# Attention heads weighed two at a time in column tiles of TensorE, with the sums of the exponentials as products of their own

## The chip, the cores and the metric

One core of a Trainium2 chip. The metric is the device time of one launch in microseconds (us), median of three runs. The engines are called by the names of the profile: PE (TensorE, the matrix products; PEld is its loading of weights), DVE (VectorE), ACT (ScalarE), POOL (GpSimd) and SP (SyncE, which issues the DMAs). Each engine works through its own queue in order; they wait for each other by semaphores.

## What is computed

x and the context are 4 x 512 x 512 (batch, channels, positions). A layer norm over the last axis, cross attention with 8 heads of 64 channels (keys and values are both the context), a residual, then a second norm and a mixture of experts. Cut to what matters here:

```python
q = layernorm(x); k = v = ctx                   # (4, 8 heads, 64 channels, 512 positions)
attn = einsum('bhdq,bhdk->bhqk', q, k)
attn = softmax(s_b * attn)                      # s_b depends on the batch alone
out  = einsum('bhqk,bhdk->bhdq', attn, v)       # divided by the sum over k
x = x + out
x = x + ffn(layernorm(x))                       # 8 experts of which 2 are taken, and a shared one
```

The norms run over 512 positions of each channel row: the 128 rows of two heads are one tile of x.

## The kernel before

There are 32 heads, weighed one by one, and 16 pairs of heads; a pair makes one 128 x 512 tile of the residual stream `x1`. Each engine has an ordered program in which `step(i, p)` is head p (0 or 1) of pair i; the steps of pairs 4 to 13 stand in a hardware loop. What an engine does in a step is for different heads, as the work is pipelined:

* PE, `step`: `scores_high` of the next head into the four banks `ps_s`; `max_scores(i + 1, p, 0)`, the scores of two of the four query blocks of the head two steps ahead, into `ps_max`; `scores_low` of the next head; the first chunk of `weigh_values`; `max_scores(i + 1, p, 1)`; the other three chunks; `spread_row`, which turns the maxima of a head into a row. `weigh_values` multiplies, for each of four chunks of 128 keys, the weights `[values | ones]` (64 columns each) with the exponentials `probs` (128 x 512, f32), so that one half of `ps_o[p]` receives the numerator and the other half the sum of the exponentials, 64 times over. An f32 product of 512 columns is two MATMUL records.
* DVE, `step`: `turn_sums` (a 64 x 512 transpose of the sums), `take_max` (half 0), `head_stats` (mean and variance of a head's x rows, two operations), `take_max` (half 1); then, for p = 0, `normalize` of the pair before (reciprocal, transpose, product); for p = 1, `tile_stats` (statistics of a finished tile of x1), `tile_turn` (a transpose of x_hat's blocks, which came through DMAs) and `values` (two transposes).
* ACT, `step`: `numerators` (copy out of `ps_o`), `exponents` (two operations), `highs` of a later head (k rounded, then `q_hi` with the scale of the statistics, then a copy of k), `max_row`, and `tile_norm` or `tile_copy`. `highs` waits in its middle for `rstd_made`; `max_row` stands behind it.
* POOL, `pair`: `queries` for two heads (with the three operations of `inverse_sigma` at the head of each: add, power -1/2, product), `add_attention`, `tile_sigma` (again `inverse_sigma`).
* SP: loads of x and of the context for each head, stores and block loads of x_hat.

A round runs through all engines: `take_max` half 0, `head_stats` on DVE; `inverse_sigma` on POOL; `q_hi`, the copy of k and `max_row` on ACT; `max_scores` half 0 on PE, which waits for `row_made`; the next `take_max`. Steps 2 and 3 of the pairs also hold the splitting of the shared expert's weights (`weights_high` on ACT, `weights_low` on DVE).

After the last step the experts' program begins: on PE the gate's products `logits(0)`, `logits(1)` (column tiles of 32 columns, L1554), one third of a shared group (`up`), then `turn_tile` of the last two tiles (x_hat transposed by PE) and the rest of the gate. DVE's head there finishes the last tiles (`add_last`, `tile_stats`). The routing and nearly all of the experts' work wait for the last tile.

Of the kernel before, what the change touches and what calls it, by code (L numbers as in the profile page):

```python
# [34 lines left out]
P = 128  # L35
# [57 lines left out]
def attention_block(nc, ctx, block, sem, dims, dram, keep):  # L93
# [26 lines left out]
    v_t = [sb(f"v_t{p}", [P, KC, 3, DH]) for p in range(2)]  # L120
    probs = [sb(f"probs{p}", [P, KC, L]) for p in range(2)]
    numer = sb("numer", [P, L])
    sums_t = sb("sums_t", [P, L])
    recip_col = sb("recip_col", [P, L // 32])
# [10 lines left out]
    rstd = [sb(f"rstd{p}", [P, 2]) for p in range(2)]  # L135
# [13 lines left out]
    ps_o = [ctx.enter_context(nc.psum_tensor(f"ps_o{p}", [P, L], F32)) for p in range(2)]  # L149
# [15 lines left out]
    rstd_step = sem("rstd_step")  # L165
    rstd_made = sem("rstd_made")
# [15 lines left out]
    sums_turned = sem("sums_turned")  # L182
    recip_made = sem("recip_made")
# [31 lines left out]
    def _(sp):  # L215
# [55 lines left out]
        for i in range(4, 6):  # L271
            load(i, i % 2)
            store(i - 4, i % 2, i % 2)
        with sp.Fori(1, (NT - 4) // 2) as k:

            for b in range(2):
                load(k * 2 + (4 + b), b)
                store(k * 2 + b, b, b)

        for t in range(NT - 4, NT - 2):  # L280
            store(t, t % 2, t % 2)
        for t, b in ((NT - 2, 2), (NT - 1, 0)):
# [5 lines left out]
    def _(pool):  # L288
# [17 lines left out]

        def queries(i, p, calls):

            pool.wait_ge(stats_made, 2 * i + p + 1)
            pool.sem_inc(pool_passed, 1)  # L310
            inverse_sigma(rstd_made, calls, mv[p], rstd[p])

            pool.wait_ge(rstd_made, 2 * i + p + 1)
# [5 lines left out]
            nc.gpsimd.tensor_scalar(q_f[:, :], xd[p][0:DH, :], rstd[p][0:DH, 0:1], rstd[p][0:DH, 1:2], ALU.mult,  # L319
                                    ALU.add).then_inc(qf_made, 1)  # L320
# [26 lines left out]
        def pair(i, calls):  # L347

            later = within(i, 0, 3)
            if later:  # L350
                queries(i + 1, 1, calls)
            if isinstance(i, int) and i == 1:
                pool.wait_ge(x1_landed, 32)
            if not isinstance(i, int) or 1 <= i < NT - 1:
                add_attention(i - 1)
            if within(i, 0, 4):
                queries(i + 2, 0, calls + 1)
            if not isinstance(i, int) or i >= 1:
                tile_sigma(i - 1, calls + 2 if within(i, 0, 4) else calls + 1 if later else calls)
# [3 lines left out]
        with pool.Fori(2, NT - 2) as i:  # L363
            pair(i, i * 3 + 2)
        calls = (NT - 2) * 3 + 2
        pair(NT - 2, calls)
        pair(NT - 1, calls + 2)
# [1337 lines left out]
```

## Time and profile before

| what | value |
|---|---|
| median of three runs | 675.17 us (674.95 to 675.64) |
| the profiled execution | 675.98 us, its span 674.2 us |
| mean granted clock of TensorE | 0.991 |
| PE busy | 641.6 us, 95% |
| DVE busy | 567.4 us, 84% |
| ACT busy | 398.9 us, 59% |
| POOL busy | 294.1 us, 44% |
| attention | about 0 to 253 us of the span |
| steady part of it | 104.39 to 232.69 us, nine pairs |

Busy shares are of the whole span. A matmul's record holds its way through the array, so records of consecutive matmuls overlap, and a busy PE isn't PE at its limit; the distance between starts says more. A line such as L509 is line 509 of the kernel. In a timeline, a row has its start, its duration, the engine, the line, what it writes and reads, and in brackets the time that the engine sat idle before it and what released it.

### The profile page before, as it was taken

To read this page: it belongs to the slowest core of one execution; us is meant where nothing else is said; L and a number is where in the kernel's file an instruction comes from. 1 tells how busy PE (TensorE), PEld (TensorE's weight loads), DVE (VectorE), ACT (ScalarE), POOL (GpSimd) and SP (SyncE) were. 2 spreads that over 40 slices of the span, in tenths; PEclk is the share of its full clock that TensorE was granted. 3 is DMA by queue.
4 is the path that set the end of the run, shared out by engine and by line. 5 is a ranking of instruction groups with operands and counts; after the bars stand their busy time and mean duration, and the time that the engine had idled before them with its cause. 6 is when DMAs were issued, how large, how long until landed. Compare 5 with 4: busy or idle time off the path is not lost.

```text
span 674.2 us, 13281 instructions
## 1 busy us (share of the span) xinstructions
PE 641.6 (95%) x3676; PEld 527.4 (78%) x3676; DVE 567.4 (84%) x923; ACT 398.9 (59%) x589; POOL 294.1 (44%) x408
## 2 busy tenths in 40 slices
PE   2799889999999998999999999999999999999997
PEld 1466556656666656998989999999999999999996
DVE  5378989999999985696799899899899899895897
ACT  4578868878878874323555655655665665663320
POOL 5367888778878732003224324423424423312000
PEclk9999999999999998899999999999999999999999
DMA  6467334444344411033799999999999999963892
GB/s 206 137 194 225 110 118 136 125 130 138 111 142 125 135 47 48 1 127 122 216 265 299 307 290 282 304 302 280 295 298 282 302 295 299 293 219 112 302 369 96
DMA packets 88542, 136.29 MB, mean 202 GB/s; under 512 B 10840, under 2 KB 48728, under 8 KB 88512
## 3 DMA queue, kind: packets, MB, share of 16 engines
q1 hardware_dynamic: 81152, 111.79, 54.3%
q0 software_dynamic: 7360, 24.12, 10.6%
q8 instruction: 15, 0.25, 0.1%
q14 instruction: 15, 0.12, 0.1%
HBM read 99.70 MB, written 20.97 MB: 179 GB/s over the span
## 4 chain that ended last, share of the span: by engine, by line
PE 60%; DVE 3%; ACT 1%; issue 1%; POOL 1%; POOLq 0%; ACTq 0%; DVEq 0%
PE ps_h L1519 13%; PE ps_h L1520 12%; PE ps_h L1521 12%; PE ps_y L1539 6%; PE ps_y L1540 6%; PE ps_y L1541 6%; PE ps_o L671 1%; PE ps_r L1564 1%; PE ps_r L1597 1%; DVE g_f L1199 0%; PE ps_max L627 0%; PE ps_s L647 0%; DVE g_lo L1208 0%; DVE xt L50 0%; PE ps_s L655 0%
## 5 line engine op out<-in xcount | busy, mean ns | idle before, releaser
L1519 PE MATMUL ps_h<-x_hi,w_hi 128*128 128x256 f32 x744 | 210.8, 283 | 0.4 <-DVE g_f L1199 0.4
L1520 PE MATMUL ps_h<-x_lo,w_hi 128*128 128x256 f32 x744 | 210.2, 283 | 0.0
L1521 PE MATMUL ps_h<-x_hi,w_lo 128*128 128x256 f32 x744 | 209.4, 281 | 0.0
L1519 PEld LDWEIGHTS ps_h<-x_hi,w_hi 128*128 128x128 f32 x744 | 134.5, 181 | 4.8 <-issue 3.1
L1520 PEld LDWEIGHTS ps_h<-x_lo,w_hi 128*128 128x128 f32 x744 | 134.3, 180 | 1.4
L1521 PEld LDWEIGHTS ps_h<-x_hi,w_lo 128*128 128x128 f32 x744 | 135.1, 182 | 0.0
L671 PE MATMUL ps_o<-probs,v_t 128*128 128x512 f32 x256 | 119.9, 592 | 0.0
L999 POOL DMA_INDIRECT ys<-y_sb,slots_out x46 | 51.7, 1123 | 106.2 <-ACT y_sb L1110 97.2
L509 DVE TENSOR_REDUCE qmax<-ps_max 128x2 fp32r<-128x1024 f32 x64 | 78.3, 1223 | 17.1 <-PE ps_max L627 15.3
L86 DVE TENSOR_TENSOR w_lo<-w_f,w_hi 128x1408 fp32r<-128x1408 f32 x50 | 80.0, 1639 | 1.3 <-ACT w_hi L75 1.3
L671 PEld LDWEIGHTS ps_o<-probs,v_t 128*128 128x128 f32 x256 | 48.7, 190 | 36.2 <-issue 31.7
L1539 PE MATMUL ps_y<-w_hi,g_hi 128*128 128x512 f32 x186 | 74.1, 398 | 1.0 <-DVE g_lo L1208 0.9
L395 ACT ACTIVATE probs<-ps_s,s_pair 128x1024 f32<-128x1024 f32 x64 | 67.8, 1110 | 11.1 <-PE ps_s L655 8.1
L627 PE MATMUL ps_max<-k_hl,q_hi 128*128 128x512 f32 x128 | 52.0, 489 | 22.8 <-POOL k_hl L315 9.0
L1540 PE MATMUL ps_y<-w_lo,g_hi 128*128 128x512 f32 x186 | 73.2, 394 | 0.0
L1541 PE MATMUL ps_y<-w_hi,g_lo 128*128 128x512 f32 x186 | 73.0, 393 | 0.0
L1110 ACT ACTIVATE y_sb<-ps_y 128x512 f32<-128x512 f32 x46 | 27.5, 599 | 70.1 <-PE ps_y L1541 70.1
L75 ACT ACTIVATE w_hi<-w_f 128x1408 fp32r<-128x1408 f32 x50 | 66.8, 1373 | 1.8 <-DMA w_f<-in_L_ffn_w_dram 1.5
L1069 ACT ACTIVATE x_hi<-xt 128x512 fp32r<-128x512 f32 x60 | 37.1, 633 | 47.0 <-DVE xt L50 47.0
L627 PEld LDWEIGHTS ps_max<-k_hl,q_hi 128*128 128x128 f32 x128 | 22.6, 198 | 47.0 <-issue 32.0
L989 POOL DMA_INDIRECT x_rows<-xn,slots_in x46 | 47.1, 1025 | 26.9 <-POOL slots_in L985 18.7
L1208 DVE TENSOR_TENSOR g_lo<-g_f,g_hi 128x256 fp32r<-128x256 f32 (+1 forms) x93 | 39.5, 424 | 11.1 <-ACT g_hi L1077 8.7
(155 smaller groups left out, 1130.5 us busy)
## 6 DMA issues: line engine op xcount, KB each, us to landing
w_f<-in_L_ffn_w_dram SPq DMA_DIRECT2D x46, 704.0 KB, 4.4
w_f<-in_L_ffn_w_dram SPq DMA_DIRECT2D x23, 512.0 KB, 4.8
xt<-x_rows SPq DMA_DIRECT2D x176, 64.0 KB
xd<-in_x_dram SPq DMA_DIRECT2D x64, 128.0 KB, 2.6
kd<-in_ctx_dram SPq DMA_DIRECT2D x64, 128.0 KB, 2.7
w_f<-in_L_ffn_w_dram SPq DMA_DIRECT2D x23, 192.0 KB, 5.8
k_rows<-in_ctx_dram SPq DMA_DIRECT2D x64, 64.0 KB, 2.0
x<-in_x_dram SPq DMA_DIRECT2D x2, 2048.0 KB, 10.7
```

What stands on the lines that cost most here:

```text
L75: nc.scalar.activation(hi[:, :, :], f[:, :, :], ACT.Copy).then_inc(made, 1)
L86: eng.tensor_tensor(lo[:, :, :], f[:, :, :], hi[:, :, :].bitcast(F32), ALU.subtract).then_inc(made, 1)
L395: nc.scalar.activation(probs[p][:, c, :], ps_s[:, c, :], ACT.Exp, scale=s_pair[:, bass.ts(i, 1)]).then_inc(exp_done, 1)
L509: nc.vector.tensor_reduce(qmax[p][:, 2 * half:2 * half + 2], ps_max[:, :, :], AX.X, ALU.max).then_inc(max_taken, 1)
L627: last = nc.tensor.matmul(ps_max[:, j, :], q_hi[p][:, bass.ts(2 * half + j, P)], k_hl[p][:, :], start=True, stop=True)
L671: last = nc.tensor.matmul(ps_o[p][:, :], v_t[b][:, c, p:p + 2, :], probs[p][:, c, :], start=c == 0, stop=c == KC - 1)
L1519: nc.tensor.matmul(acc, hi[:, c, cols], x_hi[b][:, c, :], start=c == 0, stop=False)
L1520: nc.tensor.matmul(acc, hi[:, c, cols], x_lo[b][:, c, :], start=False, stop=False)
L1521: last = nc.tensor.matmul(acc, lo[:, c, cols], x_hi[b][:, c, :], start=False, stop=c == KC - 1)
L1539: nc.tensor.matmul(ps_y[j][:, :], g_hi[0:r, m, tokens], hi[0:r, m, :], start=m == 0, stop=False)
L1540: nc.tensor.matmul(ps_y[j][:, :], g_hi[0:r, m, tokens], lo[0:r, m, :], start=False, stop=False)
L1541: last = nc.tensor.matmul(ps_y[j][:, :], g_lo[0:r, m, tokens], hi[0:r, m, :], start=False, stop=m == MH - 1)
```

## The change

Two heads are weighed side by side: the weights of head 0 lie in array columns 0 to 63, those of head 1 in 64 to 127, and both write into one `ps_o`. The column of ones leaves the weights. The sums are products with 32 columns of ones, four column tiles for two heads and two chunks (`sum_up`), accumulated over two halves; DVE turns the 128 x 512 result once, PE adds the two part sums of each head with `half_sum` (`add_halves`), and DVE takes the reciprocal from `ps_d` (`invert`). The exponentials of two pairs are kept, in `xt`'s last columns and `x_rows` and in two tiles. `numerators` is one copy for a pair.

The statistics of a pair are taken from the tile of `x1` (`pair_stats`), in the steps with p = 1, two pairs ahead; POOL's `pair_sigma` makes the scales of both heads at once and moves them between partition halves with two copies. `values`, `tile_stats` and `tile_turn` move to the steps with p = 0; `turn_sums`, `invert`, `normalize` stand in those with p = 1. Tile work follows one pair later. The last three tiles, before two, are turned by PE.

```diff
@@ POOL
+        def pair_sigma(i, calls):
+            pool.wait_ge(stats_made, i + 3)
+            nc.gpsimd.tensor_scalar(var_e[:, :], mv[0][:, 1:2], EPS, None, ALU.add).then_inc(rstd_step, 1)
...
+            nc.gpsimd.tensor_tensor(rstd[:, 0:4:2], var_e[:, :].to_broadcast([P, 2]),
+                                    minus_half[:, :].to_broadcast([P, 2]), ALU.pow).then_inc(rstd_step, 1)
...
+            nc.gpsimd.tensor_scalar(rstd[:, 1:4:2], mv[0][:, 0:1].to_broadcast([P, 2]), rstd[:, 0:1], -1.0, ALU.mult,
+                                    ALU.mult).then_inc(rstd_both, 1)
+            pool.wait_ge(rstd_both, i - 1)
+            pool.sem_inc(pool_passed, 1)
+            nc.gpsimd.tensor_copy(rstd[DH:P, 0:2], rstd[0:DH, 0:2]).then_inc(rstd_made, 1)
+            nc.gpsimd.tensor_copy(rstd[0:DH, 2:4], rstd[DH:P, 2:4]).then_inc(rstd_made, 1)
         def queries(i, p, calls):
-            pool.wait_ge(stats_made, 2 * i + p + 1)
-            inverse_sigma(rstd_made, calls, mv[p], rstd[p])
...
+                if p == 0:
+                    pair_sigma(i, calls)
+                pool.wait_ge(rstd_made, 2 * i + 2)
@@ POOL, pair: order
             if within(i, 0, 3):
                 queries(i + 1, 1, calls)
+            if not isinstance(i, int) or i >= 2:
+                tile_sigma(i - 2, calls)
+            if within(i, 0, 4):
+                queries(i + 2, 0, calls)
             if not isinstance(i, int) or 1 <= i < NT - 1:
                 add_attention(i - 1)
-            if within(i, 0, 4):
-                queries(i + 2, 0, calls + 1)
-            if not isinstance(i, int) or i >= 1:
-                tile_sigma(i - 1, ...)
@@ ACT, step
-            if within(i, p, -1):
-                numerators(*((i - 1, 1) if p == 0 else (i, 0)))
+            if p and within(i, p, -3):
+                numerators(i - 1)
@@ DVE
+        def pair_stats(i):
+            dve.wait_ge(rstd_made, 2 * i)
+            nc.vector.bn_stats(stats[0][:, :], x1[:, i, :]).then_inc(stats_raw, 1)
+            dve.wait_ge(stats_raw, i + 3)
+            nc.vector.bn_aggr(mv[0][:, :], stats[0][:, :]).then_inc(stats_made, 1)
+        def turn_sums(i):
+            dve.wait_ge(pv_done, i + 1)
+            nc.vector.transpose(sums_t[:, :], ps_d[:, :]).then_inc(sums_turned, 1)
+        def invert(i):
+            dve.wait_ge(sums_added, i + 1)
+            nc.vector.reciprocal(recip_col[:, :], ps_d[:, 0:L // 32]).then_inc(recip_made, 1)
@@ DVE, step
-            if within(i, p, -1):
-                turn_sums(*((i - 1, 1) if p == 0 else (i, 0)))
+            if p and within(i, p, -3):
+                turn_sums(i - 1)
             if within(i, p, 2):
                 take_max(i + 1, p, 0)
             if within(i, p, 3):
-                head_stats(*((i + 1, 1) if p == 0 else (i + 2, 0)))
+                if p:
+                    pair_stats(i + 2)
...
+            if p and within(i, p, -3):
+                invert(i - 1)
             if within(i, p, 2):
                 take_max(i + 1, p, 1)
-            if p == 0 and within(i, p, -1):
+            if p and within(i, p, -3):
                 normalize(i - 1)
-            if p and within(i, p, -2):
-                tile_stats(i - 1)
-            if p and within(i, p, -7):
-                tile_turn(i - 3, 1 - b)
-            if p and within(i, p, 1):
-                values(i + 1, 1 - b, turns + b)
+            if p == 0 and within(i, p, -2):
+                values(i, b, turns)
+            if p == 0 and within(i, p, -4):
+                tile_stats(i - 2)
+            if p == 0 and within(i, p, -8):
+                tile_turn(i - 4, b)
@@ PE
+        def weigh_values(i, b, c):
...
+            for p in range(2):
+                nc.tensor.matmul(ps_o[head_rows[p], :], v_t[b][:, c, p, :], probs[b][p][:, c, :], start=c == 0,
+                                 stop=c == KC - 1)
+        def add_halves(i):
+            pe.wait_ge(sums_turned, i + 1)
+            nc.tensor.matmul(ps_d[:, 0:L // 32], half_sum[:, :], sums_t[:, 0:L:32], start=True,
+                             stop=True).then_inc(sums_added, 1)
+        def sum_up(i, b, half):
...
+            for p in range(2):
+                for j in range(2):
+                    at = (2 * p + j) * 32
+                    last = nc.tensor.matmul(ps_d[at:at + 32, :], ones_f[:, 0:32], probs[b][p][:, 2 * half + j, :],
+                                            start=half == 0, stop=half == 1)
@@ PE, step
+            weighed = (i, b) if p else (i - 1, 1 - b)
             if within(i, p, 1):
                 scores_low(*following)
-            weigh_values(i, p, b, [0])
+            if p and within(i, p, -3):
+                add_halves(i - 1)
+            if some:
+                weigh_values(*weighed, 2 * (1 - p))
             if within(i, p, 2):
                 max_scores(i + 1, p, 1)
-            weigh_values(i, p, b, [1, 2, 3])
+            if some:
+                weigh_values(*weighed, 2 * (1 - p) + 1)
+                sum_up(*weighed, 1 - p)
@@ PE, after the last step
+        for c in range(2, KC):
+            weigh_values(NT - 1, 1, c)
+        sum_up(NT - 1, 1, 1)
@@ DVE, head of the experts
+        head["turn_sums"](NT - 2)
+        head["invert"](NT - 2)
+        head["normalize"](NT - 2)
         head["add_last"](NT - 2)
         split_x(-NA, -NA % 2)
+        head["tile_stats"](NT - 2)
         head["tile_turn"](NT - 4, 0)
-        head["turn_sums"](NT - 1, 0)
-        head["tile_stats"](NT - 2)
-        head["turn_sums"](NT - 1, 1)
+        head["turn_sums"](NT - 1)
+        head["invert"](NT - 1)
@@ PE, head of the experts
+        turn_tile(0, 2)
         logits(0)
+        keep["pe"]["add_halves"](NT - 1)
         logits(1)
         up(-NA, -NA % 2, [0])
-        turn_tile(0, 2)
+        turn_tile(1, 1)
         logits(2)
-        turn_tile(1, 0)
+        turn_tile(2, 0)
```

## Rows read from the trace of the kernel before

**Rows 1.** Nine pairs: length; busy PE, PEld, DVE, ACT, POOL; clock; DMA share, GB/s.
```profile
104.39:232.69 128.30, 124.35 (x434) 79.46 (x434) 119.44 (x163) 104.81 (x145) 101.89 (x145) 1.00 0.43 129
```

**Rows 2.** Who waited for whom from 105 to 232 us: total, times, longest.
```profile
ACT q_hi L380 <- POOL rstd L304: 18.7, 18, 1.2
```

**Rows 3.** Timeline, a step with p = 1: all of DVE's order from the second maximum.
```profile
139.85 1.22 DVE L509 TENSOR_REDUCE qmax<-ps_max 128x2 fp32r<-128x1024 f32 x1 [0.20 <-PE ps_max L627]
...
142.11 1.23 DVE L509 TENSOR_REDUCE qmax<-ps_max 128x2 fp32r<-128x1024 f32 x1
...
143.25 0.69 DVE L549 BATCH_NORM_STATS2 stats<-x 128x6 f32 x1
...
144.27 1.17 DVE L50 STREAM_TRANSPOSE x_turned<-x_blocks 128x512 f32<-128x512 f32 x1
...
145.33 1.11 DVE L503 STREAM_TRANSPOSE v_t<-k_rows 128x256 f32<-128x256 f32 x2
...
146.47 0.71 DVE L518 STREAM_TRANSPOSE sums_t<-ps_o 64x512 f32<-64x512 f32 x1
...
147.21 1.22 DVE L509 TENSOR_REDUCE qmax<-ps_max 128x2 fp32r<-128x1024 f32 x1
```

**Rows 4.** Timeline, the step with p = 0 behind it: the round through all engines.
```profile
149.19 0.18 DVE L495 BATCH_NORM_AGGREGATE mv<-stats 128x2 f32<-128x6 f32 x1 [0.16 <-DVE stats L490]
149.38 1.22 DVE L509 TENSOR_REDUCE qmax<-ps_max 128x2 fp32r<-128x1024 f32 x1
...
149.88 0.22 POOL L299 TENSOR_SCALAR var_e<-mv 128x1 f32<-128x1 f32 x1 [0.18 <-issue]
...
150.96 0.26 POOL L304 TENSOR_SCALAR rstd<-mv,rstd 128x1 f32<-128x1 f32 x1 [0.20 <-POOL rstd L301]
151.26 0.81 ACT L380 ACTIVATE q_hi<-xd,rstd 128x512 fp32r<-128x512 f32 x1 [0.86 <-POOL rstd L304]
151.31 1.28 POOL L315 TENSOR_TENSOR k_hl<-kd,k_hl 64x512 fp32r<-64x512 f32 x1
...
151.54 1.59 DVE L534 TENSOR_TENSOR attn<-numer,recip 128x512 f32<-128x512 f32 x1
...
154.09 1.23 DVE L509 TENSOR_REDUCE qmax<-ps_max 128x2 fp32r<-128x1024 f32 x1 [0.21 <-PE ps_max L627]
```

**Rows 5.** Timeline of PE: the last two weighings, two gate products in four column tiles, full-width work.
```profile
246.43 7.03 PE L671 MATMUL ps_o<-probs,v_t 128*128 128x512 f32 x16
...
253.39 1.92 PE L1554 MATMUL ps_l<-xt,gate_t 128*32 128x512 f32 x16
...
255.25 0.39 PE L1519 MATMUL ps_h<-x_hi,w_hi 128*128 128x256 f32 x1
```

**Rows 6.** Timeline of DVE: the first maximum in steps (0,1), (1,0), (5,0), (14,0), (14,1), in this order.
```profile
36.78 1.23 DVE L509 TENSOR_REDUCE qmax<-ps_max 128x2 fp32r<-128x1024 f32 x1 [1.10 <-PE ps_max L627]
...
43.45 1.23 DVE L509 TENSOR_REDUCE qmax<-ps_max 128x2 fp32r<-128x1024 f32 x1 [1.12 <-PE ps_max L627]
...
104.39 1.23 DVE L509 TENSOR_REDUCE qmax<-ps_max 128x2 fp32r<-128x1024 f32 x1 [0.16 <-PE ps_max L627]
...
232.69 1.23 DVE L509 TENSOR_REDUCE qmax<-ps_max 128x2 fp32r<-128x1024 f32 x1
...
239.50 1.22 DVE L509 TENSOR_REDUCE qmax<-ps_max 128x2 fp32r<-128x1024 f32 x1 [0.21 <-PE ps_max L627]
```

**Rows 7.** The page, costliest groups: splitting of weights on DVE.
```profile
L86 DVE TENSOR_TENSOR w_lo<-w_f,w_hi 128x1408 fp32r<-128x1408 f32 x50 | 80.0, 1639 | 1.3 <-ACT w_hi L75 1.3
```

**Rows 8.** Timeline of the end: last scores, DVE's finish of the last tile, its turning by PE.
```profile
245.50 1.10 PE L655 MATMUL ps_s<-q_lo,k_h 96*128 96x512 f32 x4
...
253.87 0.71 DVE L518 STREAM_TRANSPOSE sums_t<-ps_o 64x512 f32<-64x512 f32 x1
...
258.02 0.18 DVE L552 BATCH_NORM_AGGREGATE mv<-stats 128x2 f32<-128x6 f32 x1 [0.16 <-DVE stats L549]
...
261.42 0.75 PE L1572 MATMUL ps_y<-ident,x_hat 128*128 128x128 f32 x4 [1.56 <-ACT x_hat L413]
```

More of the change, by code:

```diff
@@ L134, in attention_block @@
     mv = [sb(f"mv{p}", [P, 2]) for p in range(2)]
-    rstd = [sb(f"rstd{p}", [P, 2]) for p in range(2)]
+    rstd = sb("rstd", [P, 4])
     var_e = sb("var_e", [P, 1])
@@ L270, in _ @@
             load_part(sp, weights, n, w, w_landed[n])
-        for i in range(4, 6):
-            load(i, i % 2)
-            store(i - 4, i % 2, i % 2)
+        load(4, 0)
+        load(5, 1)
+        store(0, 0, 0)
         with sp.Fori(1, (NT - 4) // 2) as k:
@@ L347, in pair @@
         def pair(i, calls):
-            later = within(i, 0, 3)
-            if later:
+            if within(i, 0, 3):
                 queries(i + 1, 1, calls)
+                if isinstance(i, int) and i == 0:
+                    calls += 1
+            if not isinstance(i, int) or i >= 2:
+                tile_sigma(i - 2, calls)
+                calls += 1
+            if within(i, 0, 4):
+                queries(i + 2, 0, calls)
             if isinstance(i, int) and i == 1:
@@ L363, in _ @@
         with pool.Fori(2, NT - 2) as i:
-            pair(i, i * 3 + 2)
-        calls = (NT - 2) * 3 + 2
+            pair(i, i * 2 + 2)
+        calls = (NT - 2) * 2 + 2
         pair(NT - 2, calls)
-        pair(NT - 1, calls + 2)
-        tile_sigma(NT - 1, calls + 3)
+        pair(NT - 1, calls + 1)
+        for t in range(2):
+            tile_sigma(NT - 2 + t, calls + 2 + t)
     @block.scalar
@@ L377, in highs @@
             nc.scalar.activation(k_hl[p][:, :], kd[p][:, :], ACT.Copy).then_inc(khi_made, 1)
-            act.wait_ge(rstd_made, 2 * i + p + 1)
+            if isinstance(i, int) and i < 2:
+                act.wait_ge(rstd_made, 2 * i + p + 1)
+            else:
+                act.wait_ge(rstd_made, 2 * i + 2)
             act.wait_ge(x_landed[p], 32 * (i + 1))
-            nc.scalar.activation(q_hi[p][:, :], xd[p][:, :], ACT.Identity, scale=rstd[p][:, 0:1],
-                                 bias=rstd[p][:, 1:2]).then_inc(qhi_made, 1)
+            nc.scalar.activation(q_hi[p][:, :], xd[p][:, :], ACT.Identity, scale=rstd[:, 2 * p:2 * p + 1],
+                                 bias=rstd[:, 2 * p + 1:2 * p + 2]).then_inc(qhi_made, 1)
             nc.scalar.activation(k_h1[p][0:DH, :], kd[p][0:DH, :], ACT.Copy).then_inc(kh1_made, 1)
@@ L448, in _ @@
         act.wait_ge(scale_made, 1)
-        exponents(0, 0)
+        exponents(0, 0, 0)
         highs(1, 0)
@@ L471, in _ @@
         nc.vector.memset(ones_f[:, :], 1.0)
-        nc.vector.memset(gate_t[:, :, :], 0.0)
-        for b in range(2):
-            last = nc.vector.memset(v_t[b][:, :, 1, :], 1.0)
-        last.then_inc(consts_made, 1)
+        nc.vector.memset(gate_t[:, :, :], 0.0).then_inc(consts_made, 1)
         dve.wait_ge(consts_made, 2)
@@ L485, in _ @@
         nc.vector.tensor_reduce(gate_sum[:, :], ident[:, :].rearrange("p (c e) -> p e c", c=KC)[:, 0:E, :], AX.X, ALU.add)
+        halves = ident[:, :].rearrange("p (a b c) -> p a b c", a=2, b=2)
+        for b in range(2):
+            nc.vector.tensor_tensor(half_sum[:, :].rearrange("p (a b c) -> p a b c", a=2, b=2)[:, :, b, :],
+                                    halves[:, :, 0, :], halves[:, :, 1, :], ALU.add)
         nc.vector.tensor_scalar(neg_ident[:, :], ident[:, :], -1.0, None, ALU.mult).then_inc(consts_made, 1)
@@ L1487, in _ @@
         nc.vector.memset(ones_b[:, :], 1.0).then_inc(S["consts_set"], 1)
-        head["tile_turn"](NT - 3, 1)
         dve.wait_ge(first["q_low"], NH)
@@ L1568, in turn_tile @@
         def turn_tile(n, b):
-            pe.wait_ge(first["x_hat"], NT - 1 + n)
+            pe.wait_ge(first["x_hat"], NT - 2 + n)
             for c in range(KC):
-                last = nc.tensor.transpose(ps_y[n][:, bass.ts(c, P)], x_hat[b][:, c:L:KC], ident[:, :])
+                last = nc.tensor.transpose(turned_at[n][:, bass.ts(c, P)], x_hat[b][:, c:L:KC], ident[:, :])
             last.then_inc(S["tile_turned"], 1)
```

171 lines of the change are left out of this document (93 added, 78 removed).

## The prediction, made before the changed kernel ran

> **What bounds the kernel now.** I read the page's 40 slices first: PE is nearly full everywhere, so PE seems to be the bound. Then I took the attention's steady stretch alone, by busy time of each engine [rows 1]: in 128.3 us, which are nine pairs or 14.26 us a pair, PE is busy 124.35 and DVE 119.44. These two shares don't tell which one sets the pace, as PE's records overlap. So I read the timeline of one pair, each engine by itself, and asked at every start whether the engine had been free or had waited.
>
> In the step with p = 1 DVE has no gap worth the name: from the first maximum at 139.85 to the next first maximum at 147.21 it is 7.36 us of one operation after another [rows 3]. In the step with p = 0 (147.21 to 154.09, 6.88 us) DVE waits, and what it waits for is a round through four engines: maximum, statistics, end of the aggregate at 149.19 + 0.18; POOL's three small operations from 149.88 to 151.22; q_hi at 151.26, which had waited 0.86 us for them; then the copy of k, the row of maxima, PE's `max_scores`, and the maximum at 154.09 [rows 3, 4]. ACT's wait for POOL's rstd is there in every step: 18 times, 18.7 us together [rows 2]. So the pair is 7.36 + 6.88 = 14.24 us, bounded by DVE's queue in one step and by the latency of this round in the other. PE has room: steps of 6.67 us are seen early, where DVE has less to do (36.78 to 43.45) [rows 6].
>
> **PE's part.** A weighing is 4 f32 products, 8 records. The gate's products show what column tiles do: two groups of four products in four tiles, 16 records too, take 1.92 us where 16 records of the weighing take 7.03 [rows 5]. If four run at once, 7.03 = 16 r + w and 1.92 = 4 r + w give r = 0.43 us a record and w = 0.2 us for the way through the array, a weighing is 3.42 us. Four products of 32 columns run in the time of one. So `sum_up` costs 0.86 us a step. For two tiles of 64 columns there is no row. If they run together, two chunks of both heads cost 1.71 us a step; one after the other, 3.42. I take the first, as the gate's tiles are the same form with another width, and keep the second as a rival. A switch between full width and tiles costs at most the distance from the gate's flow end (253.39 + 1.71 = 255.10) to the next full-width record at 255.25, 0.15 us [rows 5], and at the least nothing; there are four a step (into and out of the tiles around `max_scores`, between 64 and 32 columns, and out). I take 0.1 each. PE's step then is 6.67 - 3.42 + 1.71 + 0.86 + 0.4 = 6.2 us. PE gives 0.4 to 0.5 us a step, but PE isn't what is late.
>
> The trace's gate row agrees with four tiles at work at once. The Trainium skill ("TensorEngine Tiling (Array Packing)", Key Properties) says that a change of the tiling mode drains the engine. If each of the four changes cost the whole way through, 0.2 us, the step would be 6.6 us, still shorter than the round below; only the first two lie in DVE's way, where they would add 0.2 us a pair to what I take.
>
> **DVE's part, steps with p = 0.** From the first maximum B to the second DVE now does nothing: the statistics that filled this gap are gone. But the second maximum can't come sooner, since PE puts one chunk and the second `max_scores` before it: the distance was 142.11 - 139.85 = 2.26 and 149.38 - 147.21 = 2.17 us [rows 3, 4]. With two switches in the way I take 2.4. Behind it stand, as in the old p = 1 step, values, tile_stats, tile_turn, and then the sums' transpose of the next step: 147.21 - 142.11 = 5.10 us [rows 3]. The transpose is now 128 rows instead of 64, same 512 columns, and I price it the same 0.72 (a transpose of x's blocks, also 128x512, is 1.06, so at most 0.3 more). Sum 7.5 us (7.3 to 7.8).
>
> **The round, steps with p = 1.** The removed statistics operation saves DVE 1.0 us a pair, the second transpose of sums 0.7, but the round remains: `pair_stats` stands behind the first maximum A, POOL and then q_hi wait for it, and `max_row` stands behind q_hi. From the old 6.88 us: POOL took up the aggregate 149.88 - 149.37 = 0.51 us late because `tile_sigma` was still in its queue; that one is now done earlier (its statistics are made in the p = 0 step), so 0.3 goes and 0.2 of signalling stays. Added are a wait for the product and two copies between partition halves. A dependent next operation of POOL starts 0.35 after the start of the product (150.96 to 151.31) instead of the product's end at 0.26 [rows 4]; each small operation lasts about 0.22 to 0.26, and the second copy starts 0.1 to 0.25 after the first. The scales come 0.35 + 0.15 + 0.25 - 0.26 = 0.5 us later (0.3 to 0.8). The power of two columns instead of one is priced alike; at the most it doubles its excess over a plain small operation, +0.35. Nothing else moves: 6.88 - 0.3 + 0.5 = 7.07 us (6.7 to 7.5). DVE alone would need less here: 2.5 to the second maximum with `invert`, then 1.14, 0.74 and 1.6 (151.54, 1.59) [rows 3, 4], 5.95 us; it idles 1.1 us. What queues behind the new waits: `add_halves` waits on PE for DVE's transpose, and behind it stand a chunk and the second `max_scores`; it falls within the 2.5. Behind POOL's new wait stand `queries` of the same head, whose first product is ready 1.3 us later and so before the row of maxima, and `add_attention`, whose result is wanted by tile_stats a step later.
>
> So a pair is 7.5 + 7.07 = 14.55 us against 14.26. The pace is set by DVE in the one step and by the round in the other, as before, but all of DVE's long work has been put in the step that had none of the round's slack.
>
> **The sum over the attention**, from first maximum to first maximum [rows 6]. Step (0,1): 6.67 before, 7.07 with the round: +0.4. From (1,0) to (5,0), 60.94 us before: (1,0) has neither tile work nor round and is at PE's 6.3; (1,1) 7.07; (2,0) without tile_turn 6.44; (2,1) is DVE's 5.95 and a split of weights 1.64 [rows 7], 7.6; (3,0) 6.44 + 1.64 = 8.1; (3,1) 5.95 + 1.85 = 7.8; (4,0) 7.5; (4,1) 7.07; in all 57.9, and 0.5 for the spread of the split on DVE beside POOL: -2.6. Nine steady pairs, 128.3 before: 9 x 14.55 = 131.0, +2.7. Step (14,0), 239.50 - 232.69 = 6.81 before, no second `queries` round but all of DVE's work: 7.5, +0.7. (14,1) alike. Attention until the last scores: +1.2 us.
>
> **The end.** Before, 15.9 us lie between the last `scores_low` (245.50) and the turning of the last tile by PE (261.42) [rows 8]; PE weighs two heads in it, 6.9 us, DVE takes the last sums at 253.87, 8.4 us after. Now PE has one and a half pairs to weigh there: chunks and half sum of pair 14 (2.6 + switches 0.3), then `add_halves(14)`, which waits for DVE (values, tile_stats, tile_turn stand before the transpose: about 1.0 us), then all of pair 15 (5.1 + 0.6): 1.05 + 2.9 + 1.0 + 5.7 = 10.7 us. DVE has in the same time transpose, reciprocal, transpose, product and sum of tile 14, split_x, tile_stats and tile_turn(12), about 7 us from 4.25, so the last sums' transpose starts 11.2 us after the scores. From there: transpose 0.72, `add_halves` with its semaphores 0.45, and then as before, reciprocal to the aggregate's end and on to 261.42; that way was 261.42 - 253.87 = 7.55 us. Sum 11.2 + 0.45 + 7.55 = 19.2 us, +3.3 (1.5 to 4.5). PE has `up` and the gate to do meanwhile, as before, so none of it is hidden by more work: the same work is merely done in a longer gap. The third tile on PE is 0.6 us there and takes a DVE transpose of 1.1 us and its DMAs away, both beside the path: 0. The experts' part is unchanged.
>
> +1.2 + 3.3 = +4.5 us. The profiled execution of 675.98 us (span 674.2, 1.8 around it) would be 680.5; its median stands 0.8 below it at 675.17, so I forecast **679.6 us**. Its own range, by the ends above (-0.4 and +0.6 a pair over 11 pairs, -1.8 and +1.2 at the end), is 674 to 686.
>
> **The rivals.** (a) The small costs are nothing: switches free, second copy beside the first, POOL clear. Then steps are 7.28 and 6.65 us, 13.9 a pair: 9 x -0.33 = -3.0, another -4.5 before and behind the steady stretch, +2.5 at the end: about 670 to 672 us, **faster**. For it: every row above that stands for such a cost is an upper bound. Against it: the gate row shows 0.15 us. (b) The round isn't there: if q_hi finds its scale made, a pair is DVE's queue alone, 7.5 + 5.95 = 13.45 us, 1.1 less than forecast over 12 pairs: 666 us. For it: the change takes half of all statistics away, and 18 waits go down to 9. Against it: the statistics still come in the same step as their use. (c) Two tiles of 64 columns don't run together. PE's step is 7.9, a pair 15.8: (15.8 - 14.26) x 9 + 6 before and behind, + 3.3 and six chunks more of 0.86 at the end: 703 us. It decides as soon as a chunk of both heads takes over 1.7 us. (d) The power of two columns and the copies cost their highest value, +0.65 a pair: 684 to 686 us.
>
> **How the numbers follow.** 0.2% is 1.35 us, about what a measurement of this kernel can tell from no change. Chances: forecast with its own range without the lower part 0.50; (a) and what lies between it and the forecast 0.30; (b) 0.06; (c) 0.07; (d) 0.07. Of the 0.30, 0.18 is faster by over 0.2%, 0.12 within. Faster 0.24, same 0.12, slower 0.64. The range: 670 takes in (a), 686 (d); left out are (b), (c) and some of the edges: 670 to 686.
>
> **What would show it.** In the changed trace: a pair of first maxima 14.5 us apart; in p = 0 steps DVE without a gap from the second maximum to the next first one, in p = 1 steps an idle of about 1.1 us before the first maximum; ACT's wait for POOL's copies near 1.5 us once a pair; `sum_up` as four records at once; PE idle over 10% of the attention. The forecast is wrong if the pair is under 14.2 us, which a short way from the aggregate to the second copy (under 1.6 us) or a second maximum 2.1 us after the first would do, or if the last tile is turned less than 17 us after the last scores.

## The result and the profile after

The changed kernel takes 689.88 us (median of four runs, 686.7 to 690.62) against 675.4 us before: a ratio of 1.0196, interval 1.0174 to 1.0217, slower by some 14 us. The forecast was slower, 679.6 us, range 670 to 686: the sign held, the size was a third of what came, and the time lies outside the range.

| | before | after |
|---|---|---|
| profiled execution, us | 675.98 | 690.62 |
| its span, us | 674.2 | 688.9 |
| PE busy | 95% | 93% |
| DVE busy, us | 567.4 | 532.3 |
| nine steady pairs, us | 128.3 | 138.0 |

DVE has 35 us less to do, as meant. The nine steady pairs show that the time isn't bought with it. Busy time by engine in that stretch of the changed kernel (columns as in [rows 1]):

```profile
108.95:246.98 138.03, 123.26 (x595) 63.37 (x595) 96.27 (x135) 98.37 (x135) 98.47 (x136) 1.00 0.39 119
```

Against [rows 1], DVE fell from 119.4 to 96.3 us busy, and the stretch grew by 9.7 us. No engine is full over the stretch. Who waited for whom in the changed kernel from 112 to 240 us (total, times, longest):

```profile
DVE qmax L550 <- PE ps_max L676: 35.8, 17, 2.9
ACT q_hi L413 <- POOL rstd L328: 21.5, 8, 2.8
...
PE ps_max L676 <- ACT q_lo L419: 10.6, 8, 1.3
```

ACT's wait for POOL's scales [rows 2] is there half as often and longer in all: 8 times 2.7 us instead of 18 times 1.04. DVE now waits over 2 us a maximum for PE, PE 1.3 us for the row of maxima. So in the steps with p = 1 a latency sets the pace: the round of [rows 4], once a pair. The timeline of such a step in the changed kernel, and of the step with p = 0 behind it:

```profile
147.35 1.17 DVE L550 TENSOR_REDUCE qmax<-ps_max 128x2 fp32r<-128x1024 f32 x1
...
147.79 1.08 PE L718 MATMUL ps_o<-probs,v_t 128*64 128x512 f32 x4
...
148.46 0.66 DVE L533 BATCH_NORM_STATS2 stats<-x 128x6 f32 x1
...
149.27 0.18 DVE L536 BATCH_NORM_AGGREGATE mv<-stats 128x2 f32<-128x6 f32 x1 [0.15 <-DVE stats L533]
...
149.65 0.22 POOL L316 TENSOR_SCALAR var_e<-mv 128x1 f32<-128x1 f32 x1 [1.16 <-DVE mv L536]
150.05 0.72 POOL L319 TENSOR_TENSOR rstd<-var_e,minus_half 128x2 f32<-128x2 f32 x1 [0.18 <-POOL var_e L316]
...
150.47 1.06 PE L737 MATMUL ps_d<-probs,ones_f 128*32 128x512 f32 x8
...
150.99 0.26 POOL L323 TENSOR_SCALAR rstd<-mv,rstd 128x2 f32<-128x2 f32 x1 [0.21 <-POOL rstd L319]
151.41 0.18 POOL L327 COPY rstd<-rstd 64x2 f32<-64x2 f32 x1 [0.17 <-POOL rstd L323]
151.45 0.69 DVE L578 TENSOR_TENSOR attn<-numer,recip 128x512 f32<-128x512 f32 x1
...
151.65 0.53 POOL L328 COPY rstd<-rstd 64x2 f32<-64x2 f32 x1
...
152.22 0.81 ACT L413 ACTIVATE q_hi<-xd,rstd 128x512 fp32r<-128x512 f32 x1 [2.78 <-POOL rstd L328]
...
153.58 0.58 ACT L419 ACTIVATE q_lo<-ps_max 1x512 fp32r<-1x512 f32 x1
...
154.31 0.70 PE L676 MATMUL ps_max<-k_hl,q_hi 128*128 128x512 f32 x2 [1.32 <-ACT q_lo L419]
...
155.05 1.23 DVE L550 TENSOR_REDUCE qmax<-ps_max 128x2 fp32r<-128x1024 f32 x1 [2.91 <-PE ps_max L676]
...
156.89 0.73 PE L676 MATMUL ps_max<-k_hl,q_hi 128*128 128x512 f32 x2
...
157.66 1.22 DVE L550 TENSOR_REDUCE qmax<-ps_max 128x2 fp32r<-128x1024 f32 x1 [1.39 <-PE ps_max L676]
...
162.56 1.17 DVE L550 TENSOR_REDUCE qmax<-ps_max 128x2 fp32r<-128x1024 f32 x1
```

The reader is to see three things. The step is 155.05 - 147.35 = 7.70 us, 0.63 more than forecast, and the step behind it (p = 0) 7.51; from its second maximum at 157.66 on DVE has no gap, so this step is DVE's queue, as forecast. From q_hi to the next maximum it is 2.83 us, as before to the hundredth [rows 4]. From the aggregate's end (149.45) to q_hi it is 2.77 us, where 2.1 had been put down.

**Where the 14.7 us of span are**, from first maximum to first maximum in both profiled executions [rows 6, 8]:

| stretch | before | after | difference | forecast |
|---|---|---|---|---|
| to step (0,1) | 36.78 | 35.96 | -0.8 | 0 |
| (0,1) | 6.67 | 9.11 | +2.4 | +0.4 |
| (1,0) to (5,0) | 60.94 | 63.88 | +2.9 | -2.6 |
| nine steady pairs | 128.30 | 138.03 | +9.7 | +2.7 |
| (14,0) | 6.81 | 7.45 | +0.6 | +0.7 |
| (14,1) to the last scores | 6.00 | 5.48 | -0.5 | 0 |
| last scores to the last tile's turning | 15.92 | 19.64 | +3.7 | +3.3 |
| behind it | 412.8 | 409.4 | -3.4 | 0 |

Two more things show in the early stretch. The profile's row of the granted clock in 40 slices, the kernel after:

```profile
PEclk9989989999999999999999999999999999999999
```

In two places of the attention's first 100 us TensorE was granted less than its full clock, where the kernel before has none. By busy time in windows (columns as before) both stretches, at half the clock (1.2 GHz), in the kernel after:

```profile
34.80:41.60 6.80, 6.80 (x16) 2.83 (x16) 2.88 (x4) 3.30 (x4) 3.62 (x8) 0.51 0.36 107
...
89.00:97.00 8.00, 6.57 (x16) 2.82 (x16) 1.86 (x2) 5.11 (x8) 5.36 (x6) 0.57 0.38 123
```

Around the start of the second one stands this, from the timeline of the kernel after in step (3,1):

```profile
85.85 1.87 POOL L323 TENSOR_SCALAR rstd<-mv,rstd 128x2 f32<-128x2 f32 x1 [0.21 <-POOL rstd L319]
85.85 1.22 DVE L89 TENSOR_TENSOR w_lo<-w_f,w_hi 128x1024 fp32r<-128x1024 f32 x1
86.98 0.68 DVE L90 TENSOR_TENSOR w_lo<-w_f,w_hi 96x512 fp32r<-96x512 f32 x1
...
88.34 0.81 ACT L413 ACTIVATE q_hi<-xd,rstd 128x512 fp32r<-128x512 f32 x1 [4.47 <-POOL rstd L328]
...
90.43 1.19 PE L676 MATMUL ps_max<-k_hl,q_hi 128*128 128x512 f32 x2 [3.65 <-ACT q_lo L419]
```

POOL's product took 1.87 us instead of 0.26 and ended when DVE's split of the weights did; PE stood still for 3.65 us and then ran its products at 1.2 GHz, 1.19 instead of 0.70 us for two. Steps (3,1) and (4,0) are 10.53 and 9.57 us apart, 15.3 was forecast for both.

The -3.4 us behind the last tile is the same thing with the other sign: before, TensorE's clock stood at 0.66 of full over 260 to 275 us of the span, where the gate and a shared group run; after, it stood at 0.89 over the 16.2 us that answer to it. From the last turning to the first `down` it is 19.83 us before and 16.18 after. The traces of the experiments below agree: all that lies behind the last turning takes 409.2 to 409.6 us where 3.4 us of this place are at half clock and 410.5 to 411.5 where 6.8 are; the kernel before had 10.2 and took 412.8. Why the clock fell for longer before is open; no run shows it to be a gain of the change.

### The profile page after: what moved, and what is told of

Same layout as the page of the kernel before. It is cut to its first block, busy times and chain, and to the rows that moved or that the text cites. A ratio compares the mean times of both kernels' runs of the same rounds, so it can differ in the third digit from the quotient of the medians.

```text
span 688.9 us, 13712 instructions
## 1 busy us (share of the span) xinstructions
PE 642.1 (93%) x3968; PEld 498.7 (72%) x3968; DVE 532.3 (77%) x878; ACT 387.5 (56%) x573; POOL 297.6 (43%) x394
## 4 chain that ended last, share of the span: by engine, by line
PE 56%; DVE 5%; issue 2%; ACT 1%; POOL 0%; DVEq 0%; ACTq 0%; POOLq 0%
PE ps_h L1601 12%; PE ps_h L1602 11%; PE ps_h L1603 11%; PE ps_y L1621 6%; PE ps_y L1622 6%; PE ps_y L1623 6%; PE ps_o L718 1%; DVE x L1465 1%; DVE g_f L1279 1%; PE ps_d L737 1%; DVE x L1310 1%; PE ps_r L1679 0%; PE ps_r L1646 0%; DVE g_lo L1288 0%; DVE x_lo L1266 0%
## 5 line engine op out<-in xcount | busy, mean ns | idle before, releaser
L1603 PEld LDWEIGHTS ps_h<-x_hi,w_lo 128*128 128x128 f32 x744 | 134.8, 181 | 0.0
L676 PE MATMUL ps_max<-k_hl,q_hi 128*128 128x512 f32 x128 | 49.3, 469 | 31.7 <-ACT q_lo L419 18.4
L1067 POOL DMA_INDIRECT x_rows<-xn,slots_in x46 | 48.8, 1062 | 26.6 <-POOL slots_in L1063 19.6
L342 POOL TENSOR_TENSOR k_hl<-kd,k_hl 64x512 fp32r<-64x512 f32 x32 | 41.9, 1310 | 17.6 <-ACT k_hl L407 14.6
L50 DVE STREAM_TRANSPOSE xt<-xt 128x512 f32<-128x512 f32 x44 | 47.2, 1127 | 0.0
L413 ACT ACTIVATE q_hi<-xd,rstd 128x512 fp32r<-128x512 f32 x32 | 26.0, 812 | 36.7 <-POOL rstd L328 35.4
```

Of the source, the lines that this page charges most:

```text
L676: last = nc.tensor.matmul(ps_max[:, j, :], q_hi[p][:, bass.ts(2 * half + j, P)], k_hl[p][:, :], start=True, stop=True)
L1067: nc.gpsimd.indirect_dma_start(x_rows[:, 2 * p + j, :], None, xn, bass.IndirectOffsetOnAxis(ap=slots_in[p][:, j:j + 1], axis=0)).then_inc( ...
L1603: last = nc.tensor.matmul(acc, lo[:, c, cols], x_hi[b][:, c, :], start=False, stop=c == KC - 1)
```

## Experiments

The theory: the p = 1 step is set by the round maximum, statistics, POOL's five small operations, q_hi, row of maxima, maximum. The rival: PE's part sets it, by changes of tiling and by `add_halves`. All times are medians; ratios are to the kernel before on the same chip; step lengths are from first maximum to first maximum in the profile.

**Statistics half a pair earlier.**
```diff
-                if p:
-                    pair_stats(i + 2)
-                elif isinstance(i, int) and i == 0:
-                    head_stats(1, 1)
+                if isinstance(i, int) and i == 0:
+                    pair_stats(2) if p else head_stats(1, 1)
+                elif p == 0 and within(i, p, 4):
+                    pair_stats(i + 2)
```


> pair_stats moves from the steps with p = 1 to those with p = 0, for the same pair, so that its scales are made half a pair before q_hi asks for them. Theory 1 (the round statistics, POOL, q_hi, row of maxima sets the p = 1 step at 7.70 us): that step falls to 6.1 to 6.6 us, q_hi's wait for POOL goes from 2.7 us to under 1, the pair from 15.3 to about 14.0 us, the cold stretch of the TensorE clock near 90 us goes: 670 to 676 us in all. Theory 2 (PE's changes of tiling and add_halves set it): the pair stays at 15.3 us, 688 to 691 us.

674.13 us, ratio 0.9993 (0.9973 to 1.0013). The p = 1 step went from 7.70 to 6.28 and 6.53 us in turn, p = 0 stayed at 7.5 to 7.7, the nine pairs took 126.15 us (102.89 to 229.04). One routine of DVE (two small operations), moved by one step, gives back all 15 us: 11.9 in the nine pairs, 3.7 in (1,1) and (3,1) to (4,1). PE's work and its tiles are untouched by it, so the rival falls. (0,1) came to 7.80 instead of 9.11 us too, but the edit doesn't touch that step: its half clock was gone. The clock's stretch near 90 us became shorter (3.4 us instead of 6.8) but did not go, against the expectation.

**Without POOL's two copies.**
```diff
-                                    ALU.mult).then_inc(rstd_both, 1)
-            pool.wait_ge(rstd_both, i - 1)
-            pool.sem_inc(pool_passed, 1)
-            nc.gpsimd.tensor_copy(rstd[DH:P, 0:2], rstd[0:DH, 0:2]).then_inc(rstd_made, 1)
-            nc.gpsimd.tensor_copy(rstd[0:DH, 2:4], rstd[DH:P, 2:4]).then_inc(rstd_made, 1)
+                                    ALU.mult).then_inc(rstd_made, 2)
```


> POOL's two copies between partition halves and the wait ahead of them are left out (each half then uses its own statistics without the move, so the scales of the heads are not those of the reference). Theory 1: q_hi starts 0.9 us earlier in each of 13 rounds, the p = 1 step falls from 7.70 to about 6.8 us, 678 us in all. Theory 2: no change, 690 us.

675.49 us, ratio 1.0014 (0.9990 to 1.0037), a little more than expected. The timeline of this kernel, from the product to q_hi and to the next maximum:

```profile
155.63 0.26 POOL L323 TENSOR_SCALAR rstd<-mv,rstd 128x2 f32<-128x2 f32 x1 [0.21 <-POOL rstd L319]
...
155.93 0.82 ACT L409 ACTIVATE q_hi<-xd,rstd 128x512 fp32r<-128x512 f32 x1 [1.64 <-POOL rstd L323]
...
158.76 1.23 DVE L546 TENSOR_REDUCE qmax<-ps_max 128x2 fp32r<-128x1024 f32 x1 [0.87 <-PE ps_max L672]
```

q_hi starts 0.30 us after the product's start instead of 1.23 (152.22 - 150.99), and the p = 1 step is 6.76 us: 0.94 less for 0.93 taken out. The link is one to one. Two copies of 64 x 2 numbers cost this kernel 14 us: 8.5 in the steady pairs (129.5 us), and 3.7 in (3,1) and (4,0), where the half-clock stretch is gone too (8.88 and 7.50 us). (0,1) took 7.21 us, of which the missing copies explain 0.6 against the 7.80 of the run before; the other 1.3 are again the half clock.

**A quarter of DVE's product.**
```diff
-            nc.vector.tensor_tensor(attn[:, :], numer[:, :], recip[:, :], ALU.mult).then_inc(attn_made, 1)
+            n = L if isinstance(i, int) else L // 4
+            nc.vector.tensor_tensor(attn[:, 0:n], numer[:, 0:n], recip[:, 0:n], ALU.mult).then_inc(attn_made, 1)
```


> In the loop's pairs DVE's product attn = numer * recip covers 128 of 512 columns (the rest of the attention output is not renewed). It stands beside POOL's second copy, which took 0.53 us where the first took 0.18. If DVE's product holds POOL's copy back, the copy falls to about 0.2 us and the p = 1 step by 0.3 us, 686 us in all. If the copy is long for a reason of its own, it stays at 0.53 and the time at 690 us, as DVE has idle time behind the product.

684.93 us, ratio 1.0158 (1.0113 to 1.0202). Its timeline:

```profile
148.38 0.18 POOL L327 COPY rstd<-rstd 64x2 f32<-64x2 f32 x1 [0.17 <-POOL rstd L323]
148.41 0.29 DVE L579 TENSOR_TENSOR attn<-numer,recip 128x128 f32<-128x128 f32 x1
...
148.62 0.18 POOL L328 COPY rstd<-rstd 64x2 f32<-64x2 f32 x1
148.83 0.82 ACT L413 ACTIVATE q_hi<-xd,rstd 128x512 fp32r<-128x512 f32 x1 [2.42 <-POOL rstd L328]
```

The second copy is back at 0.18 us, the p = 1 step at 7.35 and the nine pairs at 134.8 us. That is 3.2 of the 5 us; another 1.3 are (0,1), where the program is that of the changed kernel and only the clock differs. Of the changed kernel the trace has this on the line of the second copy (durations in ns: least, median, longest; first and last start):

```profile
L328 POOL COPY rstd<-rstd x14: 182/532/538, 40.7 to 243.6; 64x2 f32<-64x2 f32 x14
```

With a quarter of the product the same three numbers are 181, 181 and 182. In the first timeline above the copy ends at 152.18, DVE's product at 152.14. So DVE's product of two SBUF tiles holds back POOL's copy until it is over, though DVE has idle time to run it in. By the Trainium skill (“SBUF — State Buffer”, section "Who interferes with whom") a DVE instruction with two inputs in SBUF contends with a GpSimd instruction that reads SBUF, as the two share a read interface that one of them holds at a time; by that rule, the trace agrees.

**Statistics per head again, all else as changed.** The edit puts `head_stats` and `inverse_sigma` of the kernel before back into both steps, in place of `pair_stats` and `pair_sigma`.

> The statistics go back to one per head, in both steps, with POOL's three small operations for each and no copies; column tiles, sums and the new order of the tile work stay. Theory 1: the p = 1 step is the round of the kernel before, about 6.9 to 7.0 us, the p = 0 step stays at 7.6 (DVE's queue), the pair is 14.6 us, 680 to 682 us in all: the column tiles alone gain nothing. Theory 2: the pair stays over 15 us. If statistics per head load DVE or POOL so that they cost more than they save: over 685 us.

681.91 us, ratio 1.0111 (1.0066 to 1.0155). The p = 1 steps are 6.8 and 7.0 us, p = 0 7.5 and 7.7, nine pairs 130.16 us against 128.30 before. So the first half of the change (column tiles, sums by PE, work moved between the steps) costs about 7 us by itself, and statistics per pair another 8. Against the kernel before, the trace has 3.7 more at the end of the attention, 1.9 in the nine pairs, 1.5 in (1,0) to (5,0) and 2.4 in (0,1), where a half-clock stretch stood again; 3.7 come back at the start and behind the last turning.

**The last split of weights moved behind (14,0).**
```diff
-            if i >= 2:
-                weights_low(2 * i - 4)
+            if i == 2:
+                weights_low(0)
...
         step(NT - 2, 0, 0, NT // 2 - 1)
+        weights_low(2)
```


> The changed kernel with the last split of the shared expert's weights on DVE (two products of SBUF tiles, 1.2 and 0.7 us) moved from behind step (3,1) to behind (14,0). In the changed kernel it stands beside POOL's pair_sigma: one of its operations took 1.87 us there instead of 0.26, q_hi waited 4.5 us, PE was idle 3.65 us and its clock fell to half. Theory: DVE's product of SBUF tiles holds POOL back. Then the first maxima of (3,1) to (4,1), 10.5 + 9.6 us apart now, come 7.7 + 7.7 apart, there is no stretch at half clock near 90 us, and (14,0) gets 0.5 to 1.5 us longer: 686 us in all. Rival: the early part is slow for its DMAs (weights, x1): the two steps stay within 1 us of 20 us, 690 us in all.

689.49 us, ratio 1.0197 (1.0149 to 1.0245): the time didn't move. The first half of the expectation held in part: steps (3,1) and (4,0) fell from 10.53 and 9.57 to 8.57 and 8.91 us, and POOL's product was 0.26 us there. But (3,1) had q_hi still waiting 2.87 us, because the split before it holds back POOL's `q_f` (1.99 us) and all behind it in its queue; 3.4 us at half clock stayed. Steps (1,0) to (5,0) came to 61.25 us instead of 63.88. (The start, which the edit doesn't touch, took 1.3 us less as well.) Against these 2.6 us (14,0) became 1.85 us longer, 9.30 instead of 7.45, and the end behind the last tile's turning 1.6, since TensorE stood at half clock for 6.8 us there instead of 3.4. The collision is real; moving the split to a full queue gives most of the gain back, and more half clock took the rest.

**Early statistics, and POOL's scales ahead of `tile_sigma`.**
```diff
+            if within(i, 0, 4):
+                queries(i + 2, 0, calls)
+                calls += 1
             if not isinstance(i, int) or i >= 2:
                 tile_sigma(i - 2, calls)
-                calls += 1
-            if within(i, 0, 4):
-                queries(i + 2, 0, calls)
```


> As the run with the statistics half a pair earlier (674 us), and POOL makes the pair's scales before tile_sigma. There q_hi still waited 1.4 us once a pair, with tile_sigma ahead of pair_sigma in POOL's queue. If that order is what is left of the round: q_hi's wait under 0.4 us, the p = 1 step from 6.4 to 6.1 us, 670 us in all. If PE and the row of maxima set the p = 1 step by now: no change, 674 us.

668.85 us, ratio 0.9905 (0.9873 to 0.9938). The same kernel a second time:

> The kernel with early statistics and POOL's scales first, once more with more rounds: 669 us, 0.8 to 1.2% under the kernel before, if the earlier interval (0.987 to 0.994) was not luck with the clock's cold stretches.

670.74 us, 0.9937 (0.9913 to 0.9962). This version beats both kernels, by 3.9 and 6.6 us against the one before and by 19 to 21 against the changed one. The p = 1 step is 6.15 us, nine pairs 124.28 us (the second time 6.2 and 6.4 in turn, 124.86). Against the early statistics alone that is 1.3 to 1.9 us; the traces don't show where the rest of the 3.4 to 5.3 us between the medians lies. q_hi's wait fell to 0.3 us in the step shown here, at most 0.7:

```profile
140.85 0.18 POOL L328 COPY rstd<-rstd 64x2 f32<-64x2 f32 x1
...
141.07 0.81 ACT L413 ACTIVATE q_hi<-xd,rstd 128x512 fp32r<-128x512 f32 x1 [0.30 <-POOL rstd L328]
...
143.21 0.59 ACT L419 ACTIVATE q_lo<-ps_max 1x512 fp32r<-1x512 f32 x1 [0.80 <-PE ps_max L684]
```

Now the row of maxima waits for PE, not for its own queue.

**The same with the late split, and with `values` back in the p = 1 steps.**

> The two edits before together: early statistics, POOL's scales first, the last split of weights late. If the collision costs the same here: another 3 us less than the run without the late split, 667 us in all. If the early scales already cover it, no difference to that run.

675.28 us, ratio 0.9994 (0.9974 to 1.0014): 6 us worse, not 3 better. DVE's queue is the bound in (14,0), so the split made this step 10.23 us instead of 7.44; `add_halves` kept PE waiting 2.73 us, and it went on at half clock, 8.4 instead of 5.5 us from (14,1) to the last scores. At the early place the edit did what was meant: (3,1) and (4,0) fell from 7.55 and 7.96 to 6.94 and 7.48 us, no half clock is left near 90 us, and (5,0) begins 2.35 us sooner. The timeline at (14,0):

```profile
233.16 2.09 POOL L350 TENSOR_TENSOR q_lo<-q_f,q_hi 64x512 fp32r<-64x512 f32 x1 [0.15 <-POOL q_f L346]
...
234.05 1.75 DVE L90 TENSOR_TENSOR w_lo<-w_f,w_hi 96x512 fp32r<-96x512 f32 x1
...
236.48 0.39 PE L725 MATMUL ps_d<-sums_t,half_sum 128*128 128x16 f32 x1 [2.73 <-DVE sums_t L558]
```

> As the last one, and values (two DVE transposes, 1.14 us) goes back from the p = 0 steps to the end of the p = 1 steps. Theory (the p = 0 step of 7.6 us is DVE's queue, the p = 1 step has DVE idle): p = 0 falls to 6.5 us, p = 1 stays at 6.1 to 6.3, the pair is 12.7 us, 655 us in all. Rival (PE's order and its tile switches set the p = 0 step): p = 0 stays over 7.2 us and the time within 3 us of the run before.

672.56 us, ratio 0.9964 (0.9935 to 0.9993), 2.7 us less than the run before it. In the traces this isn't in the steady pairs (0.2 us) but in (14,0), 8.85 instead of 10.23, and from (14,1) to the last scores, 7.0 instead of 8.4. The edit:

```diff
-            if p == 0 and within(i, p, -2):
-                values(i, b, turns)
+            if p and within(i, p, 1):
+                values(i + 1, 1 - b, turns + b)
```

Both steps are 6.9 us now: p = 0 fell from 7.6, so it was DVE's queue, but p = 1 rose from 6.2, and nine pairs take 124.90 us where they took 125.08. Neither expectation foresaw that. The waits of this kernel from 105 to 220 us name what comes next:

```profile
DVE stats L593 <- POOL x L359: 5.3, 9, 0.6
POOL k_hl L342 <- POOL x L359: 5.0, 9, 0.6
```

DVE's tile statistics wait for POOL's `add_attention`, and `k_hl` stands behind it in POOL's queue, with PE waiting for `k_hl` (nine times, 0.3 us each). That POOL's queue is the bound of a balanced pair is read from the trace alone; no run took work off POOL to show it.

**More work for PE.** The four products of the half sum in the p = 1 steps are done twice.
```diff
-            for p in range(2):
-                for j in range(2):
+            for extra in (0,) if half else (1, 0):
+                for p in range(2):
+                    for j in range(2):
...
-                                            start=half == 0, stop=half == 1)
+                                                start=half == 0, stop=bool(half == 1 or extra))
```


> The changed kernel with the four products of the half sum in the p = 1 steps done twice, 0.86 us more of PE in each of 16 such steps (the first time has no effect on the result). Theory 1 (the round sets the p = 1 step, PE waits 1.3 us in it for the row of maxima): the step stays at 7.70 us, 688 to 691 us in all, plus at most 1 us at the end. Theory 2 (PE's tiles set it): 0.9 us more in each, 702 us.

690.61 us, ratio 1.0228 (1.0208 to 1.0248), and the p = 1 step 7.70 us, nine pairs 137.99 us against 138.03. PE's 0.86 us more a pair cost nothing in the changed kernel's steady pairs. At the end they cost 0.85 us twice: 6.33 instead of 5.48 from (14,1) to the last scores, 20.49 instead of 19.64 from there to the last turning.

> The same doubling in the kernel with early statistics and POOL's scales first, whose p = 1 step is 6.15 us. PE should have no slack left there by its own sum (6.2 us): the step goes to 6.8 to 7.0, 676 to 682 us in all. If the step stays at 6.15 us, it is ACT's queue that sets it.

682.24 us, ratio 1.0099 (1.0078 to 1.0120), just above the upper end expected. The p = 1 step went from 6.15 to 7.0 us, nine pairs from 124.3 to 131.7, 0.82 us a pair for 0.86. With the round out of the way PE sets the p = 1 step, and not ACT.

## Why the prediction was wrong in size

*The bounds before.* Rightly read: DVE's queue in one step, the round in the other. The runs with early statistics and without copies confirm the round.

*PE's part.* 64-column tiles do run two at a time: in the changed kernel four records of 128 x 64 take 1.08 us, and eight of 128 x 32 1.06. Rival (c) is out. PE's step of 6.2 us was right within 0.1 for p = 1: 6.15 measured where PE sets it. Step (1,0), put at PE's 6.3, took 6.53. That PE isn't late in the changed kernel was right too.

*The p = 0 step.* 7.5 forecast, 7.51 and 7.73 in turn measured. The second maximum came 2.61 us behind the first, not 2.4: the term for the switches was 0.2 too small (0.4 for two). PE's starts say the same: its second `max_scores` starts 2.58 us behind the first (154.31 to 156.89), where it was 2.11 in the kernel before.

*The round, p = 1.* The step that failed: "The scales come ... 0.5 us later (0.3 to 0.8)". They came 1.2 later. Product to first copy 0.42 (0.35 forecast), second copy 0.24 behind it (0.15) and 0.53 long (0.25), which makes 0.93 more than the product's own end; and the way from POOL's first operation to the product took 1.34 instead of 1.08 us, 0.26 more, which the sum had at nothing ("The power of two columns instead of one is priced alike"). The 0.3 us gained by the early `tile_sigma` came as forecast, and from the aggregate to q_hi 1.89 became 2.77. The mechanism was right and every small term too small. The one not thought of is that `attn`'s product on DVE, which was put next to the copies by the same change, holds the second one back for 0.35 us (the quarter product shows it). A row of the kernel before had a sign of it: in [rows 4] that product took 1.59 us beside POOL's `k_hl`, and in the changed kernel, away from it, 0.69. The forecast took the 1.59 as the price of the product and had DVE idle for 1.1 us; it idles for 2.9. Rival (d), "+0.65 a pair", was the one that came nearest in the steady pairs (0.63 in the p = 1 step and 0.1 in the other).

*The early stretch.* -2.2 us forecast, +5.3 measured (2.4 and 2.9). Here the failing step is the working of (3,1), (4,0) and (0,1) by queues alone: "and 0.5 for the spread of the split on DVE beside POOL". The split stretches not only itself but POOL's small operations, and these are now in the round; and PE, kept waiting for 3.65 us by it, went on at half clock. Neither price was in the sum: (3,1) and (4,0) took 4.8 us more than the 15.3 forecast.

For (0,1), 9.11 us instead of 7.07 forecast, the traces tell two parts apart. With a quarter of the product the program up to the loop is that of the changed kernel, and (0,1) ran at full clock there. The step in the changed kernel, then with the quarter product (columns as before):

```profile
35.96:45.07 9.11, 9.11 (x33) 3.96 (x33) 3.23 (x4) 4.55 (x6) 5.32 (x9) 0.70 0.57 163
...
35.61:43.41 7.80, 6.92 (x33) 3.41 (x33) 3.23 (x4) 4.56 (x6) 4.41 (x9) 0.99 0.50 141
```

So 0.7 us are the round, as in the steady pairs, and 1.3 the half clock. Over the changed kernel and its variants, all but the one without copies (7.21 us), the step takes 7.8 us where at most 2.5 us of it are at half clock, and 9.0 to 9.2 where 3.9 us or more are. Ahead of the stretch PE was less full than before, 7.02 of 8.80 us busy where it had been 8.79:

```profile
26.00:34.80 8.80, 7.02 (x24) 4.93 (x21) 3.23 (x4) 5.14 (x7) 4.12 (x6) 0.99 0.20 60
```

(The clock's record begins only at 31 us: up to there both kernels' products were as slow as at half clock, four of `scores_high` in 2.02 us instead of 1.28, which the 0.99 of this window doesn't show.) Why the clock fell just there stays open: no run took these gaps away alone. Between 31 and 42 us three variants (early statistics, no copies, `values` in p = 1) had no half clock, and the others 3.4 or 6.8 us.

*The end.* +3.3 forecast, +3.7 measured. That nothing would change behind it was wrong by -3.4 us, from the clock.

So the forecast was short by 7.0 us in the steady pairs and by 7.5 in the early steps (2.0 in (0,1), 5.5 in (1,0) to (5,0)), and long by 3.4 behind the attention. The rest is -0.8, -0.1, -0.5 and +0.4, together, but for rounding, the 10.2 us between the 4.5 forecast and the 14.7 of span measured. Of the 2.0 in (0,1), 1.3 came and went with the clock between programs that are the same there, so they are bad luck; the 3.4 are the clock too, and open.

## What to carry to other kernels

An operation whose result is needed by another engine in the same step belongs as early in the schedule as its inputs allow: here they had lain in SBUF all along, and one `if` moved by a step was worth 15 us (12 of them in the steady pairs), while 35 us of DVE work taken out were worth nothing. Halving how often a round is run does not help if the round that is left becomes longer and the saved work sat beside it. Before an engine's work is made less, find the wait that ends last, and price every small operation in it singly, with what its neighbour engine will be doing at that moment.

## What the runs showed of the hardware

* A DVE product of two SBUF tiles holds POOL back: a 64x2 copy takes 0.18 us alone and 0.53 beside a 128x512 product, and a small product 1.87 us instead of 0.26 beside the split of weights. It goes both ways: in the kernel with the late split, DVE's 96x512 split took 1.75 us beside POOL's 64x512 product, 0.68 in the changed kernel, and POOL's product 2.09 instead of 1.3.
* On POOL, a chain of dependent small operations costs about 0.4 us a link here, of which 0.2 is not the operation: the starts are 149.65, 150.05 (0.40 on), 150.99 (0.94 on, the power lasts 0.72, and 0.57 for one column) and 151.41 (0.42 on). A copy that doesn't depend on the one ahead starts 0.24 behind it.
* After PE had stood still for 3.65 us its clock was granted at 1.2 GHz; two products that take 0.70 us took 1.19. Such stretches come and go between runs of nearly the same program and move the total by 1 to 3 us: (0,1) took 7.8 or 9.1 us, what lies behind the last turning 409.3 to 412.8.
* Column tiles of 64 and of 32 columns run two and four at a time with f32 operands; the two changes of tiling ahead of a second `max_scores` cost about 0.4 us together (2.58 us from start to start instead of 2.11). By the Trainium skill (“TensorEngine Tiling (Array Packing)”, section "Key Properties") a change of the tiling mode drains TensorE; by that rule, the trace agrees.
